# An attention and mixing kernel on one core: a table load and nine chain steps change engines, the output products change order

## The chip, the cores and the metric

The kernel runs on one core of one Trainium2 chip. The metric is the device time of one execution in microseconds (us). A difference is quoted as a ratio of times or in us of the span of one profiled execution.

## What is computed

The input `x` has 128 sequences of 64 rows and 1024 channels, float32. Two steps follow each other, each added to its input:

```python
x = x + attn(lora(x, A1, B1, ids1), bv_q, bv_k, bv_v)
x = x + ffn(lora(x, A2, B2, ids2), W_res, W_pre, W_post, ...)
```

`lora` multiplies each sequence by the rank-16 matrices of its own adapter. `attn` has 4 heads; its weights are a causal mask times sigmoid(4 * scores / 16), with no sum over the row. `ffn` computes 24 logits per row from the normalised row. 16 of them form a 4x4 matrix that goes through 50 Sinkhorn iterations (log-sum-exp over rows, then over columns) and mixes the row's four streams of 256 channels; 4 form a softmax that blends the streams, which then go through the 256x256 matrix W_branch, and 4 form a softmax that spreads the result over the streams again.

## The kernel before

Two sequences make a pair (128 rows), four pairs a group; there are 64 pairs and 16 groups. Since everything between input and output has rank 16 per sequence, the kernel works on small factors and on tables that it builds first. All is float32.

**Setup.** Tables in device memory combine adapters: `tab_c` (from B2, loaded whole into `zone`, 4 MB), `tab_lg` and `tab_t2` (from A2, 4 MB, loaded into `cbuf` as `a2_tab`), `tab_av`, `tab_m`. PE computes `c_table` (L430, products L442, copied out by ACT at L701, four PSUM banks deep) and `l_table` (L448 to L474). `l_table` waits for all four a2 loads (L451).

**Queues.** SP issues nearly all transfers in program order: setup loads, `load_a(0)`, `load_a(1)`, `tab_av`, `load_a(2)`, then after a wait for `l_table`'s result `tab_lg` and `load_a(3)`. A `load_a(g)` is two 1 MB loads of x (L305) and sixteen 64 KB loads of B factors (L310). ACT issues b2 (L683), two small weights, and, behind waits for the loads of group 1 (L688 to L690), the four 1 MB a2 loads (L692). Only then does its program come to `c_table` (L855). POOL issues the gathers.

**Input phase**, slots 0 to 15, one group each. PE: xb (L503, x times the B factors), query (L520), score (L535), attend (L549), cross (L559, L562), logit (L575), and L483 for `tab_t2`. ACT computes the sigmoid in steps; DVE and POOL each mask half of the weights (L1029, L1307); diag_o (L1035) on DVE prepares cross.

**Chains.** The 64 pairs form four chains `c` of 16 pairs. A chain is 106 ticks `m` on [128, 256] tiles in `zone`. A usual tick is: weigh (L1089, a product; L1315 if POOL does it), add (L1096), then on ACT log (L790) and exp(-x) (L794), whose result goes back to the next weigh, through PSUM where a bank is free. Ticks 0 to 4, 52 to 54 and 103 to 105 are special. Which ticks stand between which pieces of a slot is fixed by the tick formula (L66 to L71), the same on ACT, DVE and POOL: a chain starts at slot 4c + 4.5 and makes 10.1 ticks a slot. An input slot has 12 points for ticks, an output slot 8. So chain 1 ends in slot 18, chain 2 in slot 22 and chain 3 in slot 26. Every engine works strictly in program order.

```python
        return min(NTICK, max(0, int(RATE * (slot - 4 * c - LAG + part / pts))))
```

**Output phase**, slots 16 to 31, one group each, two halves of 512 channels. POOL: `attn_rows` (L1383, obd and the gather of av, at point 7) and `spread_u2` (L1398, ubuf, at points 0, 1, 4, 5). PE: `turn_u` (L618 transposes ubuf, ACT copies it to `ut`), then `final(g, half)` (L622): for each pair j of the group the t2 products (L640, four of 64 columns on two column groups, K = 128) and the attention products (L648, two per pair, K = 32 on the row group of j). Both sum into PSUM bank 4 + j and the last one increments `f_mm[j]`. DVE adds the bank to x and increments `f_ok[j]` (`add`, L1242 to L1248), with the ticks between adds, one point after each. PE may write bank 4 + j again once `f_ok[j]` says so. The order is final(g, 0), turn_u(g+1, 0), final(g, 1), turn_u(g+1, 1). SP stores a finished group and loads t2 (1 MB) and x rows (2 MB) of group g+2; with the store (2 MB) and av (0.5 MB) that makes 5.5 MiB a group.

Of the kernel before, what the change touches and what calls it, by code (L numbers as in the profile page):

```python
# [26 lines left out]
ALU = mybir.AluOpType  # L27
# [6 lines left out]
P = 128  # L34
B, T, D = 128, 64, 1024
H, HD, R = 4, 256, 16
# [10 lines left out]
CP = 16  # L47
# [65 lines left out]
def program(nc, io):  # L113
    with ExitStack() as ctx:
# [168 lines left out]
        def _(sp):  # L283
# [33 lines left out]
            for k, w in enumerate(("h_res", "h_pre", "h_post")):  # L317
# [90 lines left out]
        def _(pe):  # L408
# [213 lines left out]
            def final(g, half):  # L622
                u, body = g % 2, g // 2
                if half == 0:
                    pe.wait_ge(t2_in[u], 128 * (body + 1))
                    pe.wait_ge(av_in[u], 16 * (body + 1))
                    pe.wait_ge(ob_ok[u], body + 1)
                for k in range(2):
                    if half == 0:
                        pe.wait_ge(ut_ok[0], 2 * g + k + 1)  # L630
                        pe.wait_ge(ut_ok[1], 2 * g + k + 1)
                    for j in (2 * k, 2 * k + 1):
                        if g or half:

                            pe.wait_ge(f_ok[j], 2 * g + half)
                        for h in range(2):
                            n = 2 * half + h
                            for q in range(2):

                                pe.matmul(ps[64 * q:64 * q + 64, 4 + j, h * HD:(h + 1) * HD],  # L640
                                          ut[:, u, j, n * P + 64 * q:n * P + 64 * q + 64],
                                          t2[:, u, 2 * j + q, :], start=(h == 0), stop=False,
                                          skip_group_check=True)
                    for h in range(2):
                        n = 2 * half + h
                        for j in (2 * k, 2 * k + 1):
                            rows = slice(32 * j, 32 * j + 32)
                            mm = pe.matmul(ps[:, 4 + j, h * HD:(h + 1) * HD],  # L648
                                           obd[rows, u, n * P:(n + 1) * P],
                                           av[rows, u, n * HD:(n + 1) * HD], start=False,  # L650
                                           stop=True, skip_group_check=True)
# [23 lines left out]
        def _(act):  # L675
# [6 lines left out]
            for half in range(2):  # L682
# [233 lines left out]
        def _(dve):  # L916
# [181 lines left out]
            def tick_first(slot, c, m):  # L1098

                p0 = c * CP  # L1100
                if m == 1:
                    dve.wait_ge(k_a[c], 2)
                    dve.tensor_tensor(z24[c], lg_all[:, p0:p0 + CP, :],
                                      bc(rstd[c], 2, [P, CP, 24]), ALU.mult).then_inc(k_v[c], 1)
                    dve.wait_ge(in_h, 64)
                    dve.wait_ge(k_v[c], 1)
                    dve.tensor_tensor(z24[c], z24[c], bc(base24[:, :], 1, [P, CP, 24]), ALU.add
                                      ).then_inc(k_v[c], 1)
# [4 lines left out]
                elif m == 2:  # L1113
# [3 lines left out]
                    dve.wait_ge(k_v[c], 4)  # L1117
                    dve.tensor_tensor(z4(c), z4(c), bc(s4(c), 3, [P, CP, 4, 4]), ALU.subtract
                                      ).then_inc(k_v[c], 1)
                elif m == 3:  # L1120

                    dve.wait_ge(k_v[c], 5)
# [4 lines left out]
                    dve.wait_ge(k_v[c], 6)  # L1127
                    dve.tensor_tensor(z4(c), z4(c), bc(d4(c), 2, [P, CP, 4, 4]), ALU.subtract
                                      ).then_inc(k_v[c], 1)
                elif 4 <= m < 52:  # L1130
                    if m == 4:
                        dve.wait_ge(k_a[c], 4)
                    if not on_pool(slot, c, m):
                        k_weigh(c, m - 3, (m - 4) % 2 == 1)
                elif m == 52:
                    if not on_pool(slot, c, m):
                        k_weigh(c, HALF - 1, False)
                elif m == 53:
                    dve.wait_ge(k_v[c], 13)
                    dve.wait_ge(k_ln[c], HALF)  # L1140
                    dve.tensor_tensor(z4(c), z4(c),
                                      bc(lcol[c].rearrange("p (t j) -> p t j", j=4), 2,
                                         [P, CP, 4, 4]), ALU.subtract).then_inc(k_v[c], 1)
                elif m == 54:
                    dve.wait_ge(k_uv[c], HALF)
                    dve.tensor_reduce(s4(c), kr[c].rearrange("p (t i j) -> p t i j", i=4, j=4),
                                      AX, ALU.add).then_inc(k_sum[c], 1)
                elif 55 <= m < 103:
                    if not on_pool(slot, c, m):
                        k_weigh(c, m - 4, (m - 55) % 2 == 1)  # L1150
                elif m == 103:
                    dve.wait_ge(k_uv[c], 2 * HALF - 1)
                    dve.tensor_tensor(t4(c), kr[c].rearrange("p (t i j) -> p t i j", i=4, j=4),
                                      bc(uv_at(c, 2 * HALF - 2).rearrange("p (t i) -> p t i", i=4), 3,
                                         [P, CP, 4, 4]), ALU.mult).then_inc(k_v[c], 1)
                elif m == 104:
                    dve.wait_ge(k_v[c], 16)
                    dve.reciprocal(s4(c), d4(c)).then_inc(k_v[c], 1)
                elif m == 105:
                    dd = d_all[:, p0:p0 + CP, :].rearrange("p t (n w j) -> p t n w j", n=4, w=2)  # L1160
                    dve.wait_ge(k_v[c], 12)
                    dve.tensor_tensor(dd[:, :, :, 1, :],
                                      bc(hp[c][:, :, 4:8], 3, [P, CP, 4, 4]),
                                      bc(hp[c][:, :, 0:4], 2, [P, CP, 4, 4]), ALU.mult
                                      ).then_inc(d_ok[c], 1)

            def tick_last(c, m):
                if 4 <= m < 52:
                    k_add(c, m - 3)
                    if m == 4:  # L1170

                        dve.tensor_reduce(s2(c), zh(c), AX, ALU.max).then_inc(k_v[c], 1)
                        dve.wait_ge(k_v[c], 8)
                        dve.tensor_tensor(h4(c), zh(c), bc(s2(c), 3, [P, CP, 2, 4]), ALU.subtract
                                          ).then_inc(k_v[c], 1)
                    elif m == 6:
                        dve.wait_ge(k_a[c], 5)
                        dve.tensor_reduce(s2(c), h4(c), AX, ALU.add).then_inc(k_v[c], 1)
                    elif m == 7:
                        dve.wait_ge(k_v[c], 10)  # L1180
                        dve.reciprocal(s2(c), s2(c)).then_inc(k_v[c], 1)
                    elif m == 8:
                        dve.wait_ge(k_v[c], 11)
                        dve.tensor_tensor(h4(c), h4(c), bc(s2(c), 3, [P, CP, 2, 4]), ALU.mult
                                          ).then_inc(k_v[c], 1)
                elif m == 52:
                    k_add(c, HALF - 1)

                    dve.tensor_tensor(z4(c), z4(c),
                                      bc(lrow[c].rearrange("p (t i) -> p t i", i=4), 3,  # L1190
                                         [P, CP, 4, 4]), ALU.subtract).then_inc(k_v[c], 1)
                elif 55 <= m < 103:
                    k_add(c, m - 4)
                elif m == 103:
# [67 lines left out]
        def _(pool):  # L1262
# [47 lines left out]
            def k_weigh(c, n, row):  # L1310

                if n == 1:
# [5 lines left out]
                                   bc(uv[c].rearrange("p (t j) -> p t j", j=4), 2,  # L1318
                                      [P, CP, 4, 4]), ALU.mult).then_inc(k_w[c], 1)

            def ticks(slot, k, pts):
                for turn in rounds(slot, k, pts):
                    for c, m in turn:
                        if on_pool(slot, c, m):
# [3 lines left out]
                                k_weigh(c, HALF - 1, False)  # L1328
                            else:
                                k_weigh(c, m - 4, (m - 55) % 2 == 1)  # L1330

            pool.wait_ge(tm_made, 1)
            pool.dma_start(tab_m, mout).then_inc(tm_out, 16)
# [161 lines left out]
```

## Time and profile before

| | |
|---|---|
| three runs | 695.23, 696.51, 697.40 us; median 696.51 |
| the profiled execution | 695.69 us, its span 693.9 us |
| busy PE, DVE, ACT, POOL | 509.7, 460.6, 326.4, 241.2 us |
| mean granted TensorE clock | 0.825 of full speed |
| HBM traffic over the span | 244 GB/s |

The span is what the trace covers; 1.8 us of the profiled execution lie around it. Engines named with a q (SPq, ACTq) are their DMA issues. PEld is the weight load of TensorE, which overlaps PE. A matmul in float32 shows as two records, so that "x16" is eight products. In brackets stands the idle time before a row and what ended it. PEclk is the granted clock as a share of full speed.

### The profile page before, as it was taken

What the parts mean: (1) busy time and instruction counts of PE and PEld (TensorE: products, weight loads), DVE (VectorE), ACT (ScalarE), POOL (GpSimd) and SP (SyncE); (2) the same over time, 40 slices, a digit from 0 to 9 for tenths busy, and PEclk for the clock granted to TensorE, in tenths of its full rate; (3) what the DMA queues carried; (4) which work ended last, traced back from release to release, by engine and by line L of the source; (5) the groups of instructions that cost most, each with busy time, mean ns of one, the idle gap of its engine ahead of it and who ended that gap; (6) DMA issues with size and microseconds to landing.
All of it is one profiled execution on the core that took longest, in us unless ns stands there. A gap on an engine that the chain in (4) does not pass through costs nothing.

```text
span 693.9 us, 14501 instructions
## 1 busy us (share of the span) xinstructions
PE 509.7 (73%) x5004; PEld 352.4 (51%) x5004; DVE 460.6 (66%) x1156; ACT 326.4 (47%) x1120; POOL 241.2 (35%) x275
## 2 busy tenths in 40 slices
PE   3648879678897855774651677577768889999996
PEld 3537757566675644554431443344444555556563
DVE  5201124577768878888897288898888898983332
ACT  0014334366655667667767245555554544431110
POOL 0110265622431330233434622444533134434330
PEclk9959868967767778867755597788899799999998
DMA  7999189888766476440290126367678789999997
GB/s 233 353 362 334 21 276 311 253 279 276 244 216 179 136 242 204 124 131 26 58 339 1 62 92 242 113 222 276 241 269 281 269 281 371 353 400 403 399 407 298
DMA packets 91932, 166.15 MB, mean 239 GB/s; under 512 B 12278, under 2 KB 62211, under 8 KB 90771
## 3 DMA queue, kind: packets, MB, share of 16 engines
q1 hardware_dynamic: 86418, 144.57, 60.2%
q0 software_dynamic: 3872, 9.80, 4.4%
q10 hardware_dynamic: 1568, 10.85, 3.9%
q8 instruction: 40, 0.66, 0.4%
q14 instruction: 34, 0.27, 0.1%
HBM read 124.62 MB, written 44.76 MB: 244 GB/s over the span
## 4 chain that ended last, share of the span: by engine, by line
DVE 40%; PE 20%; ACT 12%; issue 9%; SPq 8%; POOL 5%; DMA 5%; ACTq 0%; DVEq 0%; POOLq 0%
DVE zone L1089 14%; DVE zone L1096 11%; DVE xt L1248 7%; ACT zone L790 5%; PE ps L640 4%; ACT ps L794 4%; SPq L310 3%; DMA cbuf<-tab_t 3%; POOL zone L1315 2%; PE ps L648 2%; PE ps L503 2%; PE ps L559 2%; PE ps L442 2%; SPq L366 2%; PE ps L549 2%
## 5 line engine op out<-in xcount | busy, mean ns | idle before, releaser
L790 ACT ACTIVATE zone<-zone 128x64 f32<-128x64 f32 x396 | 99.2, 251 | 171.5 <-DVE zone L1096 170.9
L640 PE MATMUL ps<-cbuf 128*64 128x256 f32 x1024 | 143.1, 424 | 41.6 <-ACT cbuf L904 20.9
L1096 DVE TENSOR_REDUCE zone<-zone 128x64 f32<-128x256 f32 x388 | 151.6, 414 | 24.4 <-POOL zone L1315 18.6
L1089 DVE TENSOR_TENSOR zone<-zone,ps 128x256 f32<-128x256 f32 x314 | 126.2, 416 | 45.9 <-ACT ps L794 45.1
L640 PEld LDWEIGHTS ps<-cbuf 128*64 128x64 f32 x1024 | 75.5, 150 | 95.3 <-issue 54.2
L1248 DVE TENSOR_TENSOR xt<-xt,ps 128x512 f32<-128x512 f32 x128 | 85.2, 679 | 43.6 <-PE ps L648 40.4
L1402 POOL TENSOR_TENSOR ubuf<-d_all,u_all 128x512 f32<-128x512 f32 x64 | 66.6, 1061 | 66.8 <-PE ps L618 57.0
L503 PE MATMUL ps<-xt,bt 128*32 128x128 f32 x2048 | 81.4, 325 | 6.2 <-DMA bt<-in_bx 3.9
L794 ACT ACTIVATE ps<-zone 128x64 f32<-128x64 f32 x318 | 72.4, 228 | 10.0
L503 PEld LDWEIGHTS ps<-xt,bt 128*32 128x32 f32 x2048 | 69.4, 151 | 13.8 <-DMA bt<-in_bx 4.2
L648 PE MATMUL ps<-av,obd 32*128 32x256 f32 x512 | 75.2, 412 | 0.0
L1315 POOL TENSOR_TENSOR zone<-zone 128x256 f32<-128x256 f32 x62 | 40.0, 644 | 90.4 <-ACT zone L794 89.6
L1307 POOL TENSOR_TENSOR prob<-prob,con 128x512 f32<-128x512 f32 x16 | 20.4, 1275 | 137.0 <-ACT prob L774 137.0
L904 ACT ACTIVATE cbuf<-ps 128x512 f32<-128x512 f32 x64 | 36.5, 585 | 55.7 <-PE ps L618 55.6
L648 PEld LDWEIGHTS ps<-av,obd 32*128 32x128 f32 x512 | 45.5, 192 | 30.9 <-issue 27.2
L575 PE MATMUL ps<-lbd,b2t 128*128 128x160 f32 x32 | 11.3, 444 | 54.6 <-ACT b2t L785 54.6
L618 PE MATMUL ps<-con,ubuf 128*128 128x128 f32 x256 | 39.6, 298 | 13.6 <-POOL ubuf L1402 13.6
L1019 DVE SCALAR_TENSOR_TENSOR prob<-ps,soft 128x512 f32<-128x512 f32 x32 | 21.4, 682 | 35.3 <-ACT soft L768 35.3
L618 PEld LDWEIGHTS ps<-con,ubuf 128*128 128x128 f32 x256 | 29.5, 149 | 26.8 <-POOL ubuf L1402 14.2
L483 PE MATMUL ps<-ubuf,cbuf 128*128 128x256 f32 x128 | 41.3, 479 | 0.0
L575 PEld LDWEIGHTS ps<-lbd,b2t 128*128 128x128 f32 x32 | 6.5, 251 | 59.3 <-ACT b2t L785 58.7
L1389 POOL TENSOR_TENSOR obd<-o_all,con 128x512 f32<-128x512 f32 x16 | 17.1, 1066 | 51.6 <-PE ps L648 50.1
(130 smaller groups left out, 637.5 us busy)
## 6 DMA issues: line engine op xcount, KB each, us to landing
xt<-in_x SPq DMA_DIRECT2D x32, 1024.0 KB, 7.0
xt<-in_xrow SPq DMA_DIRECT2D x32, 1024.0 KB, 7.3
out<-xt SPq DMA_DIRECT2D x32, 1024.0 KB, 6.1
bt<-in_bx SPq DMA_DIRECT2D x256, 64.0 KB
cbuf<-tab_t SPq DMA_DIRECT2D x128, 128.0 KB, 4.0
zone<-in_b2g ACTq DMA_DIRECT2D x2, 2048.0 KB, 12.0
cbuf<-in_a2c ACTq DMA_DIRECT2D x4, 1024.0 KB, 13.4
tab_t<-av SPq DMA_DIRECT2D x8, 512.0 KB
```

Of the source, the lines that this page charges most:

```text
L483: mm = pe.matmul(ps[:, 3, (j - j0) * HD:(j - j0 + 1) * HD], a2_tab[:, c * D + g * P:c * D + (g + 1) * P], wbr[:, k * HD:(k + 1) * HD], sta ...
L503: mm = pe.matmul(ps[32 * j:32 * j + 32, 0, w * P:(w + 1) * P], bt[:, u, w, 32 * j:32 * j + 32, c], xt[:, u, j, c * P:(c + 1) * P], start=( ...
L618: mm = pe.transpose(ps[:, j % 2, h * P:(h + 1) * P], ubuf[:, j % 2, h * P:(h + 1) * P], ident)
L640: pe.matmul(ps[64 * q:64 * q + 64, 4 + j, h * HD:(h + 1) * HD], ut[:, u, j, n * P + 64 * q:n * P + 64 * q + 64], t2[:, u, 2 * j + q, :], s ...
L648: mm = pe.matmul(ps[:, 4 + j, h * HD:(h + 1) * HD], obd[rows, u, n * P:(n + 1) * P], av[rows, u, n * HD:(n + 1) * HD], start=False, stop=T ...
L790: act.activation((lrow if row else lcol)[c], small[c], ACT.Ln).then_inc(k_ln[c], 1)
L794: act.activation(uv_at(c, n), (lrow if row else lcol)[c], ACT.Exp, scale=-1.0).then_inc(k_uv[c], 1)
L1089: dve.tensor_tensor(t4(c), (kr if row else kc)[c] .rearrange("p (t i j) -> p t i j", i=4, j=4), bc(uv_at(c, n - 1).rearrange("p (t j) -> p ...
L1096: dve.tensor_reduce(s4(c), t4(c), AX, ALU.add).then_inc(k_sum[c], 1)
L1248: dve.tensor_tensor(v, v, ps[:, 4 + j, :], ALU.add).then_inc(f_ok[j], 1)
L1315: pool.tensor_tensor(st[c].rearrange("p (t i j) -> p t i j", i=4, j=4), (kr if row else kc)[c] .rearrange("p (t i j) -> p t i j", i=4, j=4 ...
L1402: pool.tensor_tensor(ubuf[:, b, :].rearrange("p (k r j) -> p k r j", r=R, j=H), bc(d_all[:, pair, :].rearrange("p (k j) -> p k j", j=H), 2 ...
```

## The change

1. The four a2 loads leave ACT, with the three waits ahead of them, and go to SP behind `load_a(1)`.
2. Nine operations of every chain leave DVE for a new POOL function `k_special`, called at the same ticks. For `m` = 1 (two), 2, 3, 4, 8, 52 and 53 they keep their place in the chain; the product for `d_all` moves from tick 105 to tick 10. The scaling by 1/TAU stays on DVE but moves from tick 1 to tick 2.
3. In `final`, the attention products of all four pairs come first, for all pairs of h = 0 and then for all of h = 1, then the t2 products pair by pair. The wait for `f_ok[j]` goes to the first attention product of pair j.

```diff
@@ sync @@
             load_a(1)
+            for k in range(4):
+                sp.dma_start(a2_tab[:, 2048 * k:2048 * k + 2048],
+                             io["a2c"][:, 2048 * k:2048 * k + 2048]).then_inc(in_a2, 16)
             sp.wait_ge(avt_made, 2)
@@ scalar @@
-            act.wait_ge(b_in[1], 256)
-            for n in range(2, 4):
-                act.wait_ge(x_in[n], 16)
-            for k in range(4):
-                act.dma_start(a2_tab[:, 2048 * k:2048 * k + 2048],
-                              io["a2c"][:, 2048 * k:2048 * k + 2048]).then_inc(in_a2, 16)
@@ final @@
+                for h in range(2):
+                    n = 2 * half + h
+                    for j in range(4):
+                        if h == 0 and (g or half):
+                            pe.wait_ge(f_ok[j], 2 * g + half)
+                        rows = slice(32 * j, 32 * j + 32)
+                        pe.matmul(ps[:, 4 + j, h * HD:(h + 1) * HD],
+                                  obd[rows, u, n * P:(n + 1) * P],
+                                  av[rows, u, n * HD:(n + 1) * HD], start=(h == 0),
+                                  stop=False, skip_group_check=True)
                 for k in range(2):
                     if half == 0:
                         pe.wait_ge(ut_ok[0], 2 * g + k + 1)
                         pe.wait_ge(ut_ok[1], 2 * g + k + 1)
                     for j in (2 * k, 2 * k + 1):
-                        if g or half:
-                            pe.wait_ge(f_ok[j], 2 * g + half)
                         for h in range(2):
                             n = 2 * half + h
                             for q in range(2):
-                                pe.matmul(ps[64 * q:64 * q + 64, 4 + j, h * HD:(h + 1) * HD],
...
+                                mm = pe.matmul(ps[64 * q:64 * q + 64, 4 + j, h * HD:(h + 1) * HD],
...
-                    for h in range(2):
-                        n = 2 * half + h
-                        for j in (2 * k, 2 * k + 1):
-                            rows = slice(32 * j, 32 * j + 32)
-                            mm = pe.matmul(ps[:, 4 + j, h * HD:(h + 1) * HD],
...
-                            if h == 1:
-                                mm.then_inc(f_mm[j], 1)
+                        mm.then_inc(f_mm[j], 1)
@@ gpsimd @@
+            def k_special(c, m):
...
+                if m == 1:
+                    pool.wait_ge(k_a[c], 2)
+                    pool.tensor_tensor(z24[c], lg_all[:, p0:p0 + CP, :],
+                                       bc(rstd[c], 2, [P, CP, 24]), ALU.mult).then_inc(k_v[c], 1)
...
+                elif m == 2:
+                    pool.wait_ge(k_v[c], 4)
+                    pool.tensor_tensor(z, z, bc(small[c].rearrange("p (t i) -> p t i", i=4), 3,
+                                                [P, CP, 4, 4]), ALU.subtract).then_inc(k_v[c], 1)
...
```

## Rows read from the trace of the kernel before

**Rows 1.** The page: busy time of the engines; the chain that ended last, by engine.
```profile
PE 509.7 (73%) x5004; PEld 352.4 (51%) x5004; DVE 460.6 (66%) x1156; ACT 326.4 (47%) x1120; POOL 241.2 (35%) x275
...
DVE 40%; PE 20%; ACT 12%; issue 9%; SPq 8%; POOL 5%; DMA 5%; ACTq 0%; DVEq 0%; POOLq 0%
```

**Rows 2.** Windows: stretch, length, PE, PEld, DVE, ACT, POOL busy, PEclk, DMA, GB/s.
```profile
519.50:541.00 21.50, 15.76 (x114) 9.17 (x112) 19.01 (x49) 11.29 (x44) 6.16 (x6) 0.90 0.79 281
575.70:590.30 14.60, 13.30 (x110) 8.70 (x112) 13.10 (x29) 6.90 (x24) 5.38 (x7) 1.00 0.99 361
...
632.00:646.00 14.00, 13.83 (x112) 8.69 (x112) 5.01 (x9) 2.05 (x5) 6.03 (x7) 1.00 1.04 408
```

**Rows 3.** Timeline of setup (start, length, engine), and one window of it.
```profile
20.34 18.48 SPq L310 DMA_DIRECT2D bt<-in_bx  x16
28.37 3.72 PE L442 MATMUL ps<-zone,o_all 128*128 128x256 f32 x16
45.10 13.64 PE L442 MATMUL ps<-zone,o_all 128*128 128x256 f32 x48 [13.01 <-ACT cst L701]
67.25 3.62 PE L454 MATMUL ps<-cbuf,ubuf 128*24 128x256 f32 x61
70.80 7.69 PE L463 MATMUL ps<-cbuf 128*64 128x64 f32 x256
...
42.40:60.00 17.60, 14.59 (x57) 12.27 (x57) 0.00 (x0) 6.22 (x19) 0.00 (x0) 0.75 1.00 377
```

**Rows 4.** Timeline: t2 products after two idle times of PE.
```profile
518.88 3.60 PE L640 MATMUL ps<-cbuf 128*64 128x256 f32 x16 [3.83 <-ACT cbuf L904]
...
561.24 1.95 PE L640 MATMUL ps<-cbuf 128*64 128x256 f32 x16 [2.52 <-ACT cbuf L904]
```

**Rows 5.** Single lines: count, then ns min/median/max, first and last start.
```profile
L1103 DVE TENSOR_TENSOR zone<-lg_all,zone x4: 553/558/2444, 132.9 to 410.9; 128x384 f32<-128x384 f32 x4
...
L1118 DVE TENSOR_TENSOR zone<-zone x4: 424/424/2399, 137.4 to 414.7; 128x256 f32<-128x256 f32 x4
...
L1184 DVE TENSOR_TENSOR zone<-zone x4: 280/281/283, 148.1 to 436.2; 128x128 f32<-128x128 f32 x4
...
L1315 POOL TENSOR_TENSOR zone<-zone x62: 638/642/812, 309.8 to 497.1; 128x256 f32<-128x256 f32 x62
```

**Rows 6.** Timeline of slots 4 and 8 around two long operations of DVE.
```profile
132.90 2.44 DVE L1103 TENSOR_TENSOR zone<-lg_all,zone 128x384 f32<-128x384 f32 x1 [0.67 <-ACT zone L812]
...
137.05 1.08 PE L549 MATMUL ps<-prob,bn 128*32 128x256 f32 x8 [4.55 <-DVE prob L1029]
...
208.74 2.40 DVE L1118 TENSOR_TENSOR zone<-zone 128x256 f32<-128x256 f32 x1
...
209.22 1.06 POOL L1276 TENSOR_TENSOR mbd<-m_g,con 128x512 f32<-128x512 f32 x1
```

**Rows 7.** Timeline: PE's products of the output phase, and score in slot 0.
```profile
583.90 1.95 PE L640 MATMUL ps<-cbuf 128*64 128x256 f32 x16
...
585.78 1.13 PE L648 MATMUL ps<-av,obd 32*128 32x256 f32 x8
...
586.84 1.09 PE L618 MATMUL ps<-con,ubuf 128*128 128x128 f32 x8
...
60.33 0.71 PE L535 MATMUL ps<-qt,btc 32*128 32x256 f32 x8 [0.64 <-ACT qt L749]
```

**Rows 8.** Timeline of DVE: add of pair 3, next add, two chains, then one.
```profile
507.21 0.68 DVE L1248 TENSOR_TENSOR xt<-xt,ps 128x512 f32<-128x512 f32 x1
...
509.12 0.68 DVE L1248 TENSOR_TENSOR xt<-xt,ps 128x512 f32<-128x512 f32 x1
...
583.05 0.68 DVE L1248 TENSOR_TENSOR xt<-xt,ps 128x512 f32<-128x512 f32 x1
...
584.50 0.68 DVE L1248 TENSOR_TENSOR xt<-xt,ps 128x512 f32<-128x512 f32 x1
```

**Rows 9.** The chain that ended last: its last add (start, length).
```profile
687.69 0.69 DVE xt L1248
```

More of the change, by code:

```diff
@@ L638, in final @@
                             for q in range(2):
-                                pe.matmul(ps[64 * q:64 * q + 64, 4 + j, h * HD:(h + 1) * HD],
-                                          ut[:, u, j, n * P + 64 * q:n * P + 64 * q + 64],
-                                          t2[:, u, 2 * j + q, :], start=(h == 0), stop=False,
-                                          skip_group_check=True)
-                    for h in range(2):
-                        n = 2 * half + h
-                        for j in (2 * k, 2 * k + 1):
-                            rows = slice(32 * j, 32 * j + 32)
-                            mm = pe.matmul(ps[:, 4 + j, h * HD:(h + 1) * HD],
-                                           obd[rows, u, n * P:(n + 1) * P],
-                                           av[rows, u, n * HD:(n + 1) * HD], start=False,
-                                           stop=True, skip_group_check=True)
-                            if h == 1:
-                                mm.then_inc(f_mm[j], 1)
+                                mm = pe.matmul(ps[64 * q:64 * q + 64, 4 + j, h * HD:(h + 1) * HD],
+                                               ut[:, u, j, n * P + 64 * q:n * P + 64 * q + 64],
+                                               t2[:, u, 2 * j + q, :], start=False, stop=True,
+                                               skip_group_check=True)
+                        mm.then_inc(f_mm[j], 1)
             for u in range(2):
@@ L1100, in tick_first @@
                 p0 = c * CP
[L1101 to L1108, printed above, removed]
+                if m == 2:
                     dve.wait_ge(k_v[c], 2)
@@ L1137, in tick_first @@
                         k_weigh(c, HALF - 1, False)
[L1138 to L1143, printed above, removed]
                 elif m == 54:
@@ L1170, in tick_last @@
                     if m == 4:
+                        dve.wait_ge(k_v[c], 7)
                         dve.tensor_reduce(s2(c), zh(c), AX, ALU.max).then_inc(k_v[c], 1)
-                        dve.wait_ge(k_v[c], 8)
-                        dve.tensor_tensor(h4(c), zh(c), bc(s2(c), 3, [P, CP, 2, 4]), ALU.subtract
-                                          ).then_inc(k_v[c], 1)
                     elif m == 6:
@@ L1319, in k_weigh @@
                                       [P, CP, 4, 4]), ALU.mult).then_inc(k_w[c], 1)
+            def k_special(c, m):
+                p0 = c * CP
+                z = zz[c].rearrange("p (t i j) -> p t i j", i=4, j=4)
+                h = hp[c].rearrange("p t (w j) -> p t w j", w=2)
+                s = hsum[c].rearrange("p (t w) -> p t w", w=2)
+                if m == 1:
+                    pool.wait_ge(k_a[c], 2)
+                    pool.tensor_tensor(z24[c], lg_all[:, p0:p0 + CP, :],
+                                       bc(rstd[c], 2, [P, CP, 24]), ALU.mult).then_inc(k_v[c], 1)
+                    pool.wait_ge(in_h, 64)
+                    pool.wait_ge(k_v[c], 1)
+                    pool.tensor_tensor(z24[c], z24[c], bc(base24[:, :], 1, [P, CP, 24]), ALU.add
+                                       ).then_inc(k_v[c], 1)
+                elif m == 2:
+                    pool.wait_ge(k_v[c], 4)
+                    pool.tensor_tensor(z, z, bc(small[c].rearrange("p (t i) -> p t i", i=4), 3,
+                                                [P, CP, 4, 4]), ALU.subtract).then_inc(k_v[c], 1)
+                elif m == 3:
+                    pool.wait_ge(k_a[c], 3)
+                    pool.wait_ge(k_v[c], 6)
+                    pool.tensor_tensor(z, z, bc(dif[c].rearrange("p (t j) -> p t j", j=4), 2,
+                                                [P, CP, 4, 4]), ALU.subtract).then_inc(k_v[c], 1)
+                elif m == 4:
+                    pool.wait_ge(k_v[c], 8)
+                    pool.tensor_tensor(h, z24[c][:, :, 16:24].rearrange("p t (w j) -> p t w j", w=2),
+                                       bc(s, 3, [P, CP, 2, 4]), ALU.subtract).then_inc(k_v[c], 1)
+                elif m == 8:
+                    pool.wait_ge(k_v[c], 11)
+                    pool.tensor_tensor(h, h, bc(s, 3, [P, CP, 2, 4]), ALU.mult
+                                       ).then_inc(k_v[c], 1)
+                elif m == 10:
+                    dd = d_all[:, p0:p0 + CP, :].rearrange("p t (n w j) -> p t n w j", n=4, w=2)
+                    pool.wait_ge(k_v[c], 12)
+                    pool.tensor_tensor(dd[:, :, :, 1, :],
+                                       bc(hp[c][:, :, 4:8], 3, [P, CP, 4, 4]),
+                                       bc(hp[c][:, :, 0:4], 2, [P, CP, 4, 4]), ALU.mult
+                                       ).then_inc(d_ok[c], 1)
+                elif m == 52:
+                    pool.wait_ge(k_uv[c], HALF - 1)
+                    pool.tensor_tensor(z, z, bc(lrow[c].rearrange("p (t i) -> p t i", i=4), 3,
+                                                [P, CP, 4, 4]), ALU.subtract).then_inc(k_v[c], 1)
+                elif m == 53:
+                    pool.wait_ge(k_v[c], 13)
+                    pool.wait_ge(k_ln[c], HALF)
+                    pool.tensor_tensor(z, z, bc(lcol[c].rearrange("p (t j) -> p t j", j=4), 2,
+                                                [P, CP, 4, 4]), ALU.subtract).then_inc(k_v[c], 1)
@@ L1330, in ticks @@
                                 k_weigh(c, m - 4, (m - 55) % 2 == 1)
+                        k_special(c, m)
             pool.wait_ge(tm_made, 1)
```

21 lines of the change are left out of this document (removed).

## The prediction

> **What bounds the kernel now.** I read the page first, then the chain of waits, then windows by stage, then the timeline where the change bites. On the page no engine is full, but the chain that ended last runs 40% through DVE and 20% through PE [rows 1]: the order of dependent work decides. The windows split the output phase (385 us to the end, 16 groups). The normalisation chains of the input phase are not finished when it starts, so DVE carries three chains in slots 16 to 18, two to slot 22, one in slots 23 to 26, and none after. With two chains a slot takes about 21.5 us and DVE is busy for 19.0 of it; with one it takes 14.6 with DVE 13.1 and PE 13.3; with none it takes 14.0, PE is busy for 13.8 and the DMA engines are full at 408 GB/s [rows 2]. So DVE bounds the output phase up to about 618 us, DMA and PE together after it. In setup, PE sat 13.0 us in the middle of c_table until ACT copied [rows 3]: ACT was held by its waits for the loads of group 1, which stand ahead of the a2 loads in its program.
>
> **Part 1, the a2 loads go from ACT to SP.** Removed from ACT: three waits and four issues. Without them ACT can copy at once. The first 16 instructions of c_table took 3.72 us, 0.93 per product pair with its passes [rows 3], so 16 of them starting at 28.4 end near 43 instead of 58.7; turn, query, score and xb(1), which fill the 8.5 us from there to l_table [rows 3] and need group 1 (in place by 42.4, where ACT's wait for it ended), then end at about 51. The next late thing is a2. Its four issues stand behind load_a(1) on SP, whose issues end at 38.8 [rows 3], and ahead of tab_av and load_a(2), which have slack: group 2 is first used after l_table. From 42.4 the DMA engines must move a2 (4.2 MB) and, as tab_c is now written earlier, its 2.1 MB; at the 377 GB/s of that window [rows 3] this takes 16.7 us, so a2 is there at 59 at the latest, and at 57 if what was moved before 42.4 already counts; I take 58. l_table began at 67.25 and took 3.62 + 7.69 us [rows 3]. It starts 9.3 us earlier, but PE has then been idle for some 7 us. It may come back at the lower level (1.2 of 2.4 GHz): an idle time of 3.83 us elsewhere was followed by products at 3.60 us where the full level gives 1.95 [rows 4]. At that ratio the first 3.6 us of l_table cost some 3 us more. Gain 6 us, bounds 2 (a2 later still) and 10 (no penalty). What follows (table stores, gathers, the first mask) hangs on l_table and moves with it; SP waits for the same table before load_a(3).
>
> **Part 2, nine steps of each chain go from DVE to POOL.** (A step of the chain is a tick m; its slot follows from the tick formula.) On DVE they are two of 384 elements at 0.56 us, five of 256 at 0.42 and two of 128 at 0.28 [rows 5]: 3.8 us a chain, 15 us for four. POOL pays 0.64 for 256 elements [rows 5]; for 384 I scale to 0.96, for 128 no row is near and I take 0.35, between half of 0.64 and all of it. DVE also loses two long stalls: L1103 once took 2.44 us and L1118 once 2.40 us, both while POOL ran operations of its own [rows 5, 6]. The Trainium skill, SBUF — State Buffer, section "Who interferes with whom", says that a VectorE instruction with two SBUF inputs and a GpSimd one that reads SBUF exclude each other for a whole instruction; by that rule the trace agrees with both stalls, and it adds that the moved steps can now hold up DVE's own mask.
> In the input phase what counts is what stood ahead of the attention's steps on DVE. Slot 4: the attend products waited 4.55 us for DVE's mask, which stood behind L1103's 2.44 and L1107 [rows 6]: 3 us. Slot 8: 1.1 ahead of the mask and 2.40 ahead of diag_o [rows 6]: 3.5. Slot 12: 1.1 and 0.4. The other fifteen steps of slots 4 to 14 are 5.6 us, of which I count two thirds, since DVE also waits there: 3.8. Against it: ACT now waits for POOL's 0.64 where it waited for 0.42, and a semaphore, some 0.3 us at eight steps, 2.4; and a mask held up by a POOL step, 0.6 at three places, 1.8. Gain 8 us, bounds 3 and 12.
> In the output phase chain 3 has all nine, chain 2 three and chain 1 one: 5.5 us of DVE time where DVE is the bound. At L1118 to L1128 chain 3 waits behind POOL's spread_u2 and attn_rows (about 1 us each), and ACT, in order, behind it: 2. Gain 3.5 us, bounds -1 and 6. The Trainium skill, GPSIMD Engine Reference, section "Engine selection", speaks against the part: elementwise work with two inputs belongs on VectorE, GpSimd being about twice as slow. The rows give 0.64 against 0.42, a ratio of 1.5; at a ratio of 2 each moved step of 256 would add 0.2 us more to its chain, 4 us over all.
>
> **Part 3, the order of the output products.** Per half, PE did for pairs 0 and 1 the t2 products (1.95), then their attention products (1.13), the same for pairs 2 and 3, then turn_u (1.09) [rows 7]: 7.0 us a half in steady state. In the old order two row groups work at once. In the new one four do, and the nearest row for that is score, four products on four row groups in 0.71 us [rows 7]. Eight are two deep on each row group, as L648's four were, so they take about 1.13 instead of 2.26: PE saves 1 us a half, 2 a group.
> But it adds waits. The attention products of all pairs come first, each behind f_ok[j] of the half before, so nothing else is issued until DVE's add of pair 3 is done; queued behind it are all t2 products, and DVE's add of pair 0 of the new half waits for them. Before, pairs 0 and 1 ran while DVE still had pairs 2 and 3 to add. From the end of add 3 to f_mm[0] PE now needs two attention products on row group 3 (1.13 less a little overlap) and one pair's t2 products (1.0): 2.1 us. DVE fills of that only the chain steps between the two adds. With one chain these take 584.50 - 583.73 = 0.77 us, with two 509.12 - 507.89 = 1.23 us [rows 8]. So DVE stands 1.3 us, or 0.9 us, each time that only one step per chain lies there. Counted from the tick formula, that is 6 of 8 boundaries in slots 23 to 26, 6 in slots 19 to 21 and 1 in slot 16: 7.8 + 6.3 = 14 us. With three chains the steps cover it. PE now rests in each half; a rest of 2.52 us left the clock at the full level, one of 3.83 us was followed by the lower one [rows 4]. The single attention products break the rest into pieces of 1.3 to 2.6 us; I add 2 us for the times that it falls. Loss 16 us, bounds 8 (some steps wait for ACT anyway) and 29 (below).
> Without chains (slots 27 to 31) PE's saving is worth little: 408 GB/s is the most in any window [rows 2], and 5.77 MB a group at that rate is 14.1 us against 14.0 in the window (the slots differ by some tenths): 1 us in all, nothing if the engines are full, 4 if not. At the start of the phase the attention products come first and free pair 0 for DVE's first add 2 us earlier. At the end PE's last group is 1 us shorter, and one add of 0.69 [rows 9] instead of two follows: 1.6.
>
> **Sum.** -6 - 8 - 3.5 + 16 - 1 - 2 - 1.6 = -6.1 us. The profiled execution took 695.7 us (span 693.9), the median of the runs shown is 696.5, 0.8 above. So 689.6 for it, 690.5 as a median.
>
> **Rivals.**
> A, slower: the wait for add 3 costs more than the rest gives. Its place is each boundary between halves in slots 16 to 26, its cause that PE starts each burst at the lower level. For it: 3.60 against 1.95 us after a rest [rows 4], and two-chain slots leave PE busy for barely 6 us of 11. Against it: the rest of 2.52 us. From the end of add 3 to f_mm[0] would be 2.1 x 3.60 / 1.95 = 3.9 us, so 2.7 us at seven boundaries with two chains, 7.8 us with one chain, 0.6 at four with three: 29 us. Then -22.1 + 29 = +7: 703. It decides from 22 us of stalls, 1.7 us at each of the 13 places.
> B: the setup gain is swallowed (a2 lands late behind the bt loads, or the shift is lost at SP's pace of 18.5 us for 16 issues [rows 3]) and POOL's latency takes half of part 2. Gains 2 + 5 + 1.5 + 4.6 = 13 against 16: +3, 699.
> C: the stalls fall into waits that DVE has anyway and the l_table keeps the full level: -10 - 8 - 4 - 4.6 + 10 = -17, 680.
> D, the change doesn't do what it says: the setup wait in ACT was only a symptom and c_table waits for the second half of b2. Then only part 1 falls away: 696.5, no change.
>
> **Numbers.** Forecast 0.45 (its own range 684 to 695), A 0.18, B 0.12, C 0.13, D or a balance near zero 0.12. A difference under 0.3% (2 us) can't be told from none here. Faster by more: forecast and C, 0.58; within: D and the edges, 0.16; slower: A and B, 0.26. The range for 8 in 10, 680 to 703, takes in A's and C's values.
>
> **What would show it.** c_table without a hole from 28 us, l_table beginning at 57 to 59, and all of the input phase some 6 us earlier. L1103 to L1189 on POOL at 0.35 to 0.96 us. Eight attention products in about 1.1 us. DVE idle before L1248 of 0.9 to 1.3 us, twice a slot, released by the t2 products, slots 23 to 25 at 17 us instead of 14.6, and slots after 27 at 14.1. The forecast is wrong if these idle times are absent (C), near 3 us (A), or if l_table begins after 62 us.

## The result, and the profile after

The changed kernel is slower: 716.7 us median (713.06 to 721.37) against 696.24 us (695.23 to 697.4), a ratio of 1.0293 with the 95% interval 1.0242 to 1.0345. The forecast was 690.5 with a range of 680 to 703, so the time lies outside the range, on the side and by the mechanism of rival A. The profiled execution took 713.06 us, the fastest of its four, and its span of 711.3 us is 17.4 more than the span before; the medians differ by 20.5.

The page, as [rows 1]:

```profile
PE 519.2 (73%) x5004; PEld 353.8 (50%) x5004; DVE 446.5 (63%) x1120; ACT 326.9 (46%) x1120; POOL 264.0 (37%) x311
...
DVE 34%; PE 25%; ACT 11%; DMA 9%; issue 7%; POOL 7%; SPq 6%; POOLq 0%; DVEq 0%
...
L1207 DVE TENSOR_TENSOR xt<-xt,ps 128x512 f32<-128x512 f32 x128 | 86.9, 682 | 75.2 <-PE ps L651 61.4
```

The same line of the page before:

```profile
L1248 DVE TENSOR_TENSOR xt<-xt,ps 128x512 f32<-128x512 f32 x128 | 85.2, 679 | 43.6 <-PE ps L648 40.4
```

DVE lost 14.1 us of work and POOL gained 22.8, as part 2 says. But in the chain that ended last PE grew from 20% to 25% and DVE fell from 40% to 34%. The third line is DVE's output add (L1207 now, L1248 before): DVE idles 75.2 us ahead of it where it was 43.6, and 61.4 of them end with a t2 product. DVE now waits longer for PE. PE is busy for 9.5 us more with the same 5004 records.

Before any reading of details it helps to see where along the run the time goes. The times below are a kernel's start of an event less that of the same event in the trace before, in us: the last product of `cross` in an input slot (L562 before), DVE's first output add of an output slot. The last three columns belong to experiments told below.

| event | changed kernel | parts 1+2 | part 3 alone | part 1 alone | part 2 alone |
|---|---|---|---|---|---|
| cross, slot 0 | -8.5 | -7.9 | -3.5 | -6.8 | -0.6 |
| cross, slot 3 | -9.5 | -8.5 | -3.9 | -6.6 | -2.0 |
| cross, slot 8 | -10.8 | -11.6 | -3.9 | -6.7 | -4.3 |
| cross, slot 15 | -13.0 | -14.2 | -4.0 | -6.7 | -6.9 |
| first add, slot 16 | -14.6 | -13.9 | -4.9 | -6.7 | -6.5 |
| first add, slot 19 | -14.3 | -16.5 | -0.5 | -6.7 | -9.2 |
| first add, slot 27 | +17.3 | -14.5 | +33.3 | -5.4 | -6.9 |
| first add, slot 31 | +15.8 | -13.8 | +32.5 | -5.2 | -7.4 |

Up to slot 19 the changed kernel is 14 us ahead. In slots 19 to 26 it loses 31.6 us, and behind them it gains 1.5 by the first add of slot 31. The third column is also a warning: its setup is that of before, yet this trace is 3.5 us ahead at slot 0 and 3.9 at slot 3. The fifth is 2.0 ahead at slot 3, before any step of a chain has run. A single trace can't tell such a shift in setup from none.

**Setup.** The timeline of PE and of SP's queue, as [rows 3]:

```profile
28.51 14.08 PE L445 MATMUL ps<-zone,o_all 128*128 128x256 f32 x64
39.64 2.66 SPq L325 DMA_DIRECT2D cbuf<-in_a2c  x4
57.48 5.15 PE L457 MATMUL ps<-cbuf,ubuf 128*24 128x256 f32 x64 [5.79 <-DMA cbuf<-in_a2c]
62.55 7.68 PE L466 MATMUL ps<-cbuf 128*64 128x64 f32 x256
```

c_table runs through without the hole of 13.0 us, and l_table starts at 57.48 where it started at 67.25. It waits for a2 now. Its first block takes 5.15 us for 64 records where 61 took 3.62 [rows 3].

**The steps on POOL.** Single lines, then the timeline of PE in slot 4 and of POOL and DVE in slot 8 (before: [rows 5, 6]). In the first four rows stand the count, then ns min/median/max, first and last start.

```profile
L1288 POOL TENSOR_TENSOR zone<-lg_all,zone x4: 834/838/851, 125.5 to 396.4; 128x384 f32<-128x384 f32 x4
L1292 POOL TENSOR_TENSOR zone<-zone,base x4: 1135/1266/1279, 126.4 to 397.4; 128x384 f32<-128x384 f32 x4
L1296 POOL TENSOR_TENSOR zone<-zone x4: 637/649/650, 128.9 to 400.4; 128x256 f32<-128x256 f32 x4
L1305 POOL TENSOR_TENSOR zone<-zone x4: 412/414/415, 133.7 to 408.9; 128x128 f32<-128x128 f32 x4
```

```profile
126.90 0.64 PE L552 MATMUL ps<-prob,bn 128*32 128x256 f32 x8 [1.89 <-DVE prob L1025]
...
197.85 0.84 POOL L1288 TENSOR_TENSOR zone<-lg_all,zone 128x384 f32<-128x384 f32 x1
198.83 1.28 POOL L1292 TENSOR_TENSOR zone<-zone,base 128x384 f32<-128x384 f32 x1
...
197.72 1.53 DVE L1025 TENSOR_TENSOR prob<-prob,con 128x512 f32<-128x512 f32 x1 [1.19 <-ACT prob L770]
...
200.15 0.29 DVE L1100 TENSOR_SCALAR zone<-zone 128x256 f32<-128x256 f32 x1 [0.57 <-POOL zone L1292]
```

The attend products of slot 4 wait 1.89 us instead of 4.55, but `cross` behind them then waits 2.19 us where it was 0.25: DVE's diag_o and ACT stand behind POOL's steps. From `cross` of slot 3 to that of slot 5 the changed kernel gains nothing (-9.5, then -9.0 us), parts 1 and 2 alone gain 1.1 and part 2 alone 0.4. From slot 7 to slot 9, around the steps of slot 8, they gain 2.3, 2.8 and 2.8. Most of the steps cost on POOL about what was taken for them: 0.84 us for the product of 384 elements (0.96 taken), 0.41 for 128 (0.35 taken), and 1.27 instead of 0.96 for the one that adds `base`. DVE's mask, 0.69 us in slot 8 before, took 1.53 here: about the length of POOL's L1288 beside it more. In slots 4 and 12, where it began 0.47 and 0.37 us after L1288, it took 0.91 and 1.04.

**The boundary between two halves**, as [rows 8]. Two chains, timeline of PE and DVE in slot 20:

```profile
497.91 2.07 PE L638 MATMUL ps<-av,obd 32*128 32x256 f32 x10 [2.78 <-DVE xt L1207]
499.91 3.68 PE L651 MATMUL ps<-cbuf 128*64 128x256 f32 x16
...
497.18 0.68 DVE L1207 TENSOR_TENSOR xt<-xt,ps 128x512 f32<-128x512 f32 x1
497.78 0.74 DVE L1085 TENSOR_TENSOR zone<-zone,ps 128x256 f32<-128x256 f32 x2
498.44 0.74 DVE L1092 TENSOR_REDUCE zone<-zone 128x64 f32<-128x256 f32 x2
...
501.94 0.69 DVE L1207 TENSOR_TENSOR xt<-xt,ps 128x512 f32<-128x512 f32 x1 [2.76 <-PE ps L651]
```

PE stood 2.78 us for the add of pair 3, then took 2.07 us for the last five attention products and 1.9 more until pair 0 had its t2 products. DVE had the two steps of each chain to do, 1.3 us, and then stood 2.76. From the end of add 3 to add 0 of the next half are 4.1 us; before it was 1.2 [rows 8]. With one chain, in slot 24:

```profile
590.81 0.68 DVE L1207 TENSOR_TENSOR xt<-xt,ps 128x512 f32<-128x512 f32 x1
...
594.22 0.69 DVE L1207 TENSOR_TENSOR xt<-xt,ps 128x512 f32<-128x512 f32 x1 [1.88 <-PE ps L651]
...
591.54 1.13 PE L638 MATMUL ps<-av,obd 32*128 32x256 f32 x10 [0.76 <-DVE xt L1207]
592.60 3.72 PE L651 MATMUL ps<-cbuf 128*64 128x256 f32 x18
```

Windows of slots 20, 24 and 28, one slot each, as [rows 2]:

```profile
488.70:515.20 26.50, 20.10 (x114) 11.50 (x112) 18.96 (x48) 11.08 (x44) 6.15 (x6) 0.76 0.65 238
585.00:602.90 17.90, 16.19 (x115) 9.73 (x113) 13.10 (x29) 6.90 (x24) 6.15 (x6) 0.87 0.79 259
651.50:665.50 14.00, 12.24 (x122) 8.10 (x120) 5.55 (x9) 2.17 (x4) 7.37 (x8) 1.00 1.03 398
```

DVE does the same 19 us of work in slot 20, but the slot takes 26.5 us. The granted clock is 0.76, where [rows 2] had 0.90, and PE is busy for 20.1 us with products of the kind that took 15.8. Slot 24 has 17.9 us instead of 14.6. Slot 28, without a chain, takes 14.0 as before, with the DMA engines full (1.03). Among the slots without a chain it is not the rule: slot 27 took 12.3 us, slot 30 took 11.9, and slot 29 took 17.2 at a granted clock of 0.80.

DVE's idle times ahead of the first add of a half, read from the timeline of DVE, are, for the eight boundaries with two chains, 2.92, 1.89, 2.76, 2.76, 2.48, 2.47, 1.63 and 2.29, and for six with one chain 1.38, 2.35, 1.88, 1.39, 2.55 and 2.25: 31.0 us together. In the trace before, none of these 14 adds has an idle time. That is the 31.6 us, but for 0.6.

### The profile page after: what moved, and what is told of

It reads as the page before. It is cut to its first block, busy times and chain, and to the rows that moved or that the text cites. A ratio compares the mean times of both kernels' runs of the same rounds, so it can differ in the third digit from the quotient of the medians.

```text
span 711.3 us, 14504 instructions
## 1 busy us (share of the span) xinstructions
PE 519.2 (73%) x5004; PEld 353.8 (50%) x5004; DVE 446.5 (63%) x1120; ACT 326.9 (46%) x1120; POOL 264.0 (37%) x311
## 4 chain that ended last, share of the span: by engine, by line
DVE 34%; PE 25%; ACT 11%; DMA 9%; issue 7%; POOL 7%; SPq 6%; POOLq 0%; DVEq 0%
DVE zone L1085 12%; DVE zone L1092 9%; DVE xt L1207 8%; PE ps L651 8%; PE ps L638 6%; ACT zone L786 4%; ACT ps L790 4%; SPq L310 4%; DMA out<-xt 3%; DMA xt<-in_xrow 3%; DMA cbuf<-in_a2c 2%; PE ps L562 2%; POOL zone L1274 2%; PE ps L506 2%; PE ps L552 2%
## 5 line engine op out<-in xcount | busy, mean ns | idle before, releaser
L651 PE MATMUL ps<-cbuf 128*64 128x256 f32 x1024 | 150.9, 460 | 0.0
L1207 DVE TENSOR_TENSOR xt<-xt,ps 128x512 f32<-128x512 f32 x128 | 86.9, 682 | 75.2 <-PE ps L651 61.4
L638 PE MATMUL ps<-av,obd 32*128 32x256 f32 x512 | 84.3, 498 | 61.7 <-DVE xt L1207 59.6
L651 PEld LDWEIGHTS ps<-cbuf 128*64 128x64 f32 x1024 | 85.7, 168 | 66.1 <-issue 44.0
L506 PE MATMUL ps<-xt,bt 128*32 128x128 f32 x2048 | 76.8, 311 | 9.0 <-DMA bt<-in_bx 5.1
L506 PEld LDWEIGHTS ps<-xt,bt 128*32 128x32 f32 x2048 | 66.0, 147 | 15.6 <-issue 5.4
L621 PE MATMUL ps<-con,ubuf 128*128 128x128 f32 x256 | 37.2, 289 | 5.8 <-POOL ubuf L1410 5.8
L486 PE MATMUL ps<-ubuf,cbuf 128*128 128x256 f32 x128 | 39.8, 465 | 0.0
L1015 DVE SCALAR_TENSOR_TENSOR prob<-ps,soft 128x512 f32<-128x512 f32 x32 | 21.4, 682 | 19.2 <-ACT soft L764 19.2
```

The source lines that it names most:

```text
L486: mm = pe.matmul(ps[:, 3, (j - j0) * HD:(j - j0 + 1) * HD], a2_tab[:, c * D + g * P:c * D + (g + 1) * P], wbr[:, k * HD:(k + 1) * HD], sta ...
L506: mm = pe.matmul(ps[32 * j:32 * j + 32, 0, w * P:(w + 1) * P], bt[:, u, w, 32 * j:32 * j + 32, c], xt[:, u, j, c * P:(c + 1) * P], start=( ...
L621: mm = pe.transpose(ps[:, j % 2, h * P:(h + 1) * P], ubuf[:, j % 2, h * P:(h + 1) * P], ident)
L638: pe.matmul(ps[:, 4 + j, h * HD:(h + 1) * HD], obd[rows, u, n * P:(n + 1) * P], av[rows, u, n * HD:(n + 1) * HD], start=(h == 0), stop=Fal ...
L651: mm = pe.matmul(ps[64 * q:64 * q + 64, 4 + j, h * HD:(h + 1) * HD], ut[:, u, j, n * P + 64 * q:n * P + 64 * q + 64], t2[:, u, 2 * j + q, ...
L1207: dve.tensor_tensor(v, v, ps[:, 4 + j, :], ALU.add).then_inc(f_ok[j], 1)
```

## The experiments

Three theories stood against each other. **W**: PE's wait for the add of pair 3 is the loss, lengthened by the lower clock. **P**: the steps on POOL are late in the output phase. **O**: the order of the products or their packing on four row groups costs something by itself.

**1. The parts apart.** Four kernels: parts 1 and 2 with the old `final`; part 3 alone; part 1 alone; part 2 alone. Each keeps or drops whole hunks of the diff above.

> Parts 1 and 2 of the change, with the output products in the old order. Theory W (the wait for the add of pair 3, lengthened by the lower clock, costs the 32 us of the output phase): 696.2 - 13 from the input phase - 3 from the output phase = about 680 us, output slots 19 to 26 as before (two chains 21 to 22 us, one chain 14.5). Rival P (the steps on POOL hold up the chains in the output phase, and the new order is not to blame): about 712 us, slots 19 to 26 as long as after the change (25.5 and 18).

> Only the new order of the output products, on the kernel before. W: 696.2 + 32 - 2 = about 726 us; DVE idle before its first add of a half 2.5 to 3 us with two chains. P: about 696 us.

> Only the a2 loads on SP. Setup 8.5 us shorter in the trace after the change; if it is this part alone and nothing takes it back: 696.2 - 8.5 = 688 us. If the shift is lost behind SP's issues or the loads of groups 2 to 5: 692 us or more.

> Only the nine chain steps on POOL. From the input phase -4.5 us (the rest of its 13 us), from the output phase -3 us: about 689 us. Rival P: slower than before, 705 us or more.

| kernel | median us | ratio to before (95%) |
|---|---|---|
| before, same chip | 697.27 | |
| parts 1+2 | 685.27 | 0.9813 (0.9758 to 0.9868) |
| part 3 alone | 730.22 | 1.0447 (1.0389 to 1.0505) |
| part 1 alone | 690.10 | 0.9882 (0.9819 to 0.9945) |
| part 2 alone | 690.08 | 0.9888 (0.9822 to 0.9955) |

P falls: both other parts gain 7.2 us each, 12.0 together, where 16 (680 us) had been expected. The loss is all part 3's, 33.0 us alone, and 32.5 on top of the other two (20.5 slower than before with them, where they alone are 12.0 faster). The windows of parts 1 and 2, slots 20 and 24:

```profile
481.60:503.00 21.40, 16.63 (x107) 9.79 (x105) 19.38 (x50) 10.93 (x43) 7.75 (x8) 0.84 0.78 278
562.60:577.20 14.60, 13.88 (x114) 8.89 (x113) 13.08 (x29) 6.90 (x24) 6.22 (x7) 1.00 0.96 337
```

The lengths are those of [rows 2]. Slot 23 is not: it took 17.3 us instead of 14.5, in parts 1 and 2 as in part 2 alone. In both a rest of PE of 3.94 us at the end of slot 22 is followed by products at the lower level, and the granted clock of slot 23 is 0.77; before, a rest of 2.52 us at that place was followed by the full level [rows 4], and the slot had 1.00. The clock alone is no bound here: at 0.84 slot 20 takes 21.4 us, as a two-chain slot at 0.90 does [rows 2], since DVE has work while PE is slower.

**2. Attention first, but within two pairs.** On parts 1 and 2; the wait for pair 3 no longer stands ahead of pair 0's products, while the attention products still come first.

```diff
                 for k in range(2):
+                    for h in range(2):
+                        n = 2 * half + h
+                        for j in (2 * k, 2 * k + 1):
+                            if h == 0 and (g or half):
+                                pe.wait_ge(f_ok[j], 2 * g + half)
...
-                        if g or half:
-                            pe.wait_ge(f_ok[j], 2 * g + half)
```

> Parts 1 and 2, and the attention products ahead of the t2 products within each half of the group (pairs 0 and 1, then pairs 2 and 3), so that f_ok[2] and f_ok[3] are waited for only behind the products of pairs 0 and 1. W: no stall at the boundaries, 683 to 685 us, as with the old order. Rival O (attention products ahead of t2 products are what costs, wherever the waits stand): near 716 us.

684.35 us, ratio 0.9824 (0.9775 to 0.9873), before 696.13 on this chip. The slots are again 21.0, 21.4, 20.6 and 21.7 us with two chains. O's first half falls: that attention comes first costs nothing.

**3. The wait alone.** Parts 1 and 2 with the old order of products, and one wait more:

```diff
+                if g or half:
+                    pe.wait_ge(f_ok[3], 2 * g + half)
                 for k in range(2):
```

> Parts 1 and 2 with the products in the old order, and one wait more: every half begins with the wait for f_ok[3]. W: the first add of a half now waits for both pairs' t2 and attention products, 3.1 us at the full level and 5.7 at the lower, so 2 to 4.5 us at each of 16 boundaries: 725 to 745 us. Rival O: about 685 us.

744.5 us, ratio 1.0703 (1.0659 to 1.0746): 59 us more than parts 1 and 2, by a wait on which no data depends. Timelines of PE and DVE in slot 20 of it:

```profile
520.59 3.68 PE L645 MATMUL ps<-cbuf 128*64 128x256 f32 x16 [5.57 <-issue]
524.20 2.08 PE L653 MATMUL ps<-av,obd 32*128 32x256 f32 x8
...
519.59 0.68 DVE L1210 TENSOR_TENSOR xt<-xt,ps 128x512 f32<-128x512 f32 x1
...
526.31 0.69 DVE L1210 TENSOR_TENSOR xt<-xt,ps 128x512 f32<-128x512 f32 x1 [4.72 <-PE ps L653]
```

PE rested 5.57 us, and from add 3 to the next add 0 are 6.0 us, since the products of pairs 0 and 1 all stand between. The changed order is milder than the bare wait: three of the eight attention products are issued ahead of the wait for add 3, and between it and pair 0's last product stand the other five and one pair's t2 products, not those of two pairs. So the order as such isn't the fault; the wait is.

**4. The clock taken out.** The changed kernel, with products of zeros that PE adds into bank 4 while it would wait. They change no value.

```diff
                         if h == 0 and (g or half):
+                            if j >= 2 and 3 <= g <= 10:
+                                for _ in range(((2, 5) if g < 7 else (0, 2))[j - 2]):
+                                    pe.matmul(ps[:, 4, 0:HD], zer[:, :], con[:, 0:HD],
+                                              start=False, stop=False, skip_group_check=True)
                             pe.wait_ge(f_ok[j], 2 * g + half)
```

> The changed kernel with filler products (a zero matrix, added into bank 4) ahead of the waits for f_ok[2] and f_ok[3]: two and five in the groups of slots 19 to 22, none and two in slots 23 to 26. They add nothing to the result and keep PE at work. W says that about 1.9 of the 4.0 us from add 3 to the first add of the next half are the lower clock: the stalls of 2.8 us fall to 1.0 to 1.3 in slots 19 to 22, and the time to about 705 us. If the clock has no part in it: 717 us or more.

710.11 us, ratio 1.0203 (1.0164 to 1.0242), 5 us over what was expected. The window of slot 20, and the timelines of PE and DVE at its boundary:

```profile
486.10:509.40 23.30, 21.93 (x142) 14.22 (x140) 19.45 (x48) 11.59 (x46) 7.67 (x8) 1.00 0.75 271
...
495.81 1.13 PE L642 MATMUL ps<-av,obd 32*128 32x256 f32 x10 [0.43 <-DVE xt L1213]
496.87 2.38 PE L655 MATMUL ps<-cbuf 128*64 128x256 f32 x20
...
495.08 0.68 DVE L1213 TENSOR_TENSOR xt<-xt,ps 128x512 f32<-128x512 f32 x1
...
498.00 0.69 DVE L1213 TENSOR_TENSOR xt<-xt,ps 128x512 f32<-128x512 f32 x1 [0.93 <-PE ps L655]
```

With the full level the stall is 0.93 us instead of 2.76, and slots 19 and 20 take 22.2 and 23.3 us against 25.9 and 26.5 in the changed kernel and 21.0 and 21.4 with the old order. So of 5 us a slot the wait itself is about 1.6 (with whatever the fillers hold up) and the lower level about 3.5. Later the filling fails. In slot 21 PE rested 1.80 us for add 2, and the five fillers behind it took 4.04 us where they took 2.4 in slot 20; only then came the products that add 3, over at 529.5, had set free (timeline of PE):

```profile
528.83 4.04 PE L638 MATMUL ps<-con,zer 128*128 128x256 f32 x10
532.80 1.16 PE L642 MATMUL ps<-av,obd 32*128 32x256 f32 x10
```

Slots 21 and 22 took 25.6 and 26.4 us, at a granted clock of 0.93 and 0.85. So this run shows the split for slots 19 and 20 and gives no remedy.

**5. Waits that come earlier.** Two more orders on parts 1 and 2. One is experiment 2's up to slot 26 and the change's from slot 27, where no chain is left. The other does the attention products of pairs 0, 1 and 2, the t2 products of 0 and 1, and then pair 3's attention and the rest, so that nothing waits for more than add 2:

```diff
+                def attention(pairs):
...
-                for k in range(2):
+                attention((0, 1, 2))
+                for k in range(2):
+                    if k == 1:
+                        attention((3,))
```

> As the kernel with the attention products first within two pairs, but the order of the change from slot 27 on, where no chain runs and a group took 12 us of PE instead of 13.9. DMA sets the pace there: at most 2 us less than that kernel, 681 to 684 us. If PE sets it: 5 us less or more, 677 us.

> Parts 1 and 2, the attention products of pairs 0, 1 and 2 first, then the t2 products of pairs 0 and 1, then pair 3. PE now waits at the head of a half for the add of pair 2, one add and one point of ticks earlier than in the change. W: the 0.9 us (two chains) and 1.3 us (one) that were missing at the full clock level are covered by that add and those ticks (0.68 + 1.2, or 0.68 + 0.8 us), and at the lower level about 0.3 to 1 us a boundary is left: 684 to 692 us. Rival O (the packed attention products in front are what costs, not how late the add is that they wait for): above 705 us.

The first took 686.13 us, ratio 0.9858 (0.9786 to 0.9929): no gain over experiment 2. In slots 28 to 30 the DMA engines are full in either order (shares of 1.03 to 1.04). The second took 682.77 us, ratio 0.9809 (0.9744 to 0.9873), before 696.6, a little less than the 684 to 692 expected. Its slot 20:

```profile
486.00:507.00 21.00, 17.73 (x106) 10.16 (x107) 18.97 (x50) 11.08 (x44) 6.08 (x6) 0.84 0.76 285
```

One place less in the queue of waits, add 2 instead of add 3, and the slots have their old length (21.0, 21.4, 21.8, 21.5, then 14.5): the 31 us are gone, though three row groups still work at once. So O's other half, the packing, falls too, as far as three row groups can show it; all four without the wait were not run. One slot of this trace without a chain, 28, took 18.9 us at a granted clock of 0.82: DVE waited 4.74 us for the x rows there, PE then rested 2.27 us, and its next t2 products took 3.68 us for 16 records. Parts 1 and 2, experiment 2 and this one beat the kernel before by 1.8 to 1.9%; which of the three is best can't be told, as their intervals overlap.

## Why the prediction was wrong

**Part 1 (-6, bounds 2 and 10).** Right in its steps. The hole went, l_table began at 57.48 (58 forecast), and a2 was what came last. Its products after the rest of 5.79 us started at the lower level, but this cost some 1.4 us, not 3, as the second block took the same 7.68. Part 1 alone gave 1.2% (0.6 to 1.8), 7.2 us. Rival D is excluded: c_table has no second wait. So is B's first half.

**Part 2 (-8 and -3.5).** Right in sign, too large in size. Alone it gave 7.2 us (3 to 12 by the interval). From slot 3, where the chains have not begun, to slot 15 the traces show 3.5 (changed kernel), 5.7 (parts 1+2) and 4.9 us (part 2 alone) for the 8 forecast. Of the 3 us read from [rows 6] for slot 4 at most 1.1 came: the attend products wait 2.7 us less, and `cross` 1.9 us more, as DVE waits for L1292 (1.27 us where 0.96 was scaled) and ACT for L1296. Slot 8 gave 2.3 to 2.8 of its 3.5. The page that the forecast drew on, the Trainium skill, SBUF — State Buffer, section "Who interferes with whom", says that such a DVE operation with two SBUF inputs and one of GpSimd exclude each other; by that rule the trace agrees in slot 8: the mask took 1.53 us instead of 0.69, the difference being L1288's 0.84. The mask had begun 0.13 us before L1288, and it was the mask that was lengthened. The other rule, the Trainium skill, GPSIMD Engine Reference, section "Engine selection", gives about twice the time of VectorE; here the rows give 0.84 against 0.56, 0.65 against 0.42 and 0.41 against 0.28, a factor of 1.5, and more only for L1292 (1.27 against 0.56). In the output phase parts 1 and 2 run 2.6 us further ahead by slot 19, near the 3.5 forecast, and lose 2.8 again in slot 23, at a granted clock of 0.77; part 2 alone does the same (2.7, then 2.9). By the last add nothing and 0.9 us of the 3.5 are left. Experiments 2 and 5 don't show that loss (15.0, 14.5, 14.5 us).

**Part 3 (+16, bounds 8 and 29).** Here the forecast failed. The place and DVE's side were right: the stalls lie ahead of add 0, are released by the t2 products, and fill 31.0 of 31.6 us. At the full level even the size was right, 0.93 us measured for 0.9 with two chains. The step that failed is the price of the clock: "The single attention products break the rest into pieces of 1.3 to 2.6 us; I add 2 us for the times that it falls." In fact PE's granted clock was 0.76 to 0.77 in each of slots 19 to 22. With two chains the way from the end of add 3 to add 0 was 3.8 to 4.1 us at each boundary, not 2.1, and the stall 2.4 us on average instead of 0.9. The forecast looked at one rest at a time, and took the one of 2.52 us [rows 4] for an acquittal. The new wait puts a rest ahead of every burst, and a slower burst makes the next rest no shorter, since DVE waits as well. Experiment 4 shows the price: without the rests the stall was 0.93 us.
Smaller errors lie in the same term. In slots 19 to 22 there were eight stalls with two chains, not six: the boundary inside slot 22 and the one into slot 23, counted as covered by more steps, stood 1.63 and 2.29 us too. The one counted in slot 16 came, with 1.61 us, and three with three chains stood 0.5 each, where the sum had none; slots 16 to 18 took 79.9 us, with the old order 76.9. And with one chain the stall was 2.0 us on average, not 1.3: in the row of slot 24 the clock holds for the attention products (1.13 us) and falls in the t2 products after it (3.72 for 18 records, where [rows 7] have 1.95 for 16). So part 3 cost 31.6 us in slots 19 to 26 and some 3 in slots 16 to 18, in place of 14 + 2.

The small terms: the start of the phase gained 1.6 us (2 forecast). From slot 27 to the last add the changed kernel needs 65.3 us where it was 66.4, 1.1 in place of 1 + 1.6; the two can't be told apart, and slot 29 alone lost 3.

**Rival A** was the case, with 3.9 us from add 3 to `f_mm[0]` (4.1 measured to the start of add 0) and 29 us of stalls in slots 16 to 26 (34 measured, 31.0 of them in slots 19 to 26). It came out at 703 since the gains stood at 22.1, where the changed kernel was 14.3 us ahead when slot 19 began. Against the span that A foresaw, 7 us over before, the trace has 10.4 more: about half by the stalls and half by the other terms, which gained some 17 us and not 22.1. The median lies another 3.6 us above the profiled execution. Its chance, 0.18, was too low. What spoke for it, PE busy for 6 us of 11 between two boundaries, was weighed against a single row. C is excluded: none of the 14 adds had a wait before into which its stall could fall, and DVE's other idle time in slots 19 to 26 is 17 us in both traces.

Summed anew from the traces: -14.3 up to slot 19, +31.6 for slots 19 to 26, and -1.1 up to the last add give +16.2. The 1.2 left of the 17.4 lie behind it: from the start of the last add to the end of the span are 6.7 us, 5.6 before.

## What to carry to other kernels

A wait for the last buffer of a round, put ahead of the work for the first one, ends the overlap of two engines even where the work behind it becomes shorter: 2 us of PE's work were saved in a group (11.8 us busy instead of 13.9 in slot 30, at the full level), and 5 us lost in a slot with two chains. Here the grouping of the products made no difference that the runs could tell, as long as the first burst of a round needed only what the other engine had finished early; add 2 instead of add 3 was enough. And price a new wait on PE at the lower level of its clock if the wait recurs in every round: one rest that left the clock alone says nothing about a row of them.

## What the runs showed of the hardware that was not expected

The level of the clock did not go by the longest rest. In slot 20 of before PE's longest rests were 3.83 and twice 0.77 us, and the granted clock was 0.90; with the change they were twice 2.78 us, and the clock was 0.76; with fillers the longest rest was 0.43 us, and the clock 1.00. PE's busy time doesn't tell which it was: it is 15.8 of 21.5 us in slot 21 of before (0.90) and 20.1 of 26.5 with the change (0.76), as the same products take longer at the lower level. And fillers are no safe means: one slot later five of them took 4.04 us, ahead of real work, and the granted clock was 0.85 in slot 22.

In slot 8 a DVE operation of 0.69 us was lengthened by the time of the POOL operation beside it (0.84 for 0.84). On POOL the addition of `base` took 1.27 us for 384 elements where a product of the same size took 0.84, though both have a broadcast operand, and 1.14 in the one of four cases without DVE's mask beside it. Why it is slower was not tried.
